# Attention with layer norms: TensorE's order laid out in blocks of four steps, second products over 512 columns, transposed maxima in the t banks, and a last batch that stays on the chip

## The edit

TensorE's and ScalarE's programs go forward in blocks of four steps. In a block TensorE issues the same eight plain and eight shifted score products, and two second products of 512 columns in place of four halves; what else a block needs (transposes, projections, output products) stands at its head. Transposes of the maxima take banks of `t_ps`. The output product of a batch becomes one product with `wo` over 512 columns (`mixed_heads`), a copy by ScalarE, an addition of x by GpSimd and four products of 256 columns, where there were eight. The last batch's sums stay in SBUF: its denominators are spread by products with `den_sel`, and its heads multiplied from there (`first_dens`, `last_heads`).

```diff
 LEAD = 16
-PV_LAG = 4
-FIRST, LAST = -22, STAGES * STEPS + 9 * STEPS
+BLOCK = 4
+FIRST, LAST = -24, STAGES * STEPS + 9 * STEPS
...
 def query_at(at):
-    return prepared_at(at, -8, 2, -15)
+    return prepared_at(at, -8, 4, -16)
 
 
 def key_at(at):
-    return prepared_at(at, -8, 4, -13)
+    return prepared_at(at, -7, 0, -12)
 
 
 def value_at(at):
-    return prepared_at(at, -7, 2, -11)
+    return prepared_at(at, -7, 4, -8)
 
 
 def maxima_at(at):
-    return stage_at(at, -1, 3)
+    return stage_at(at, -1, 4)
+
+
+def mixed_at(at):
+    b = batch_at(at, 6, 4)
+    return b if b != BATCH - 1 else None
+
+
+def first_dens_at(at):
+
+    return at == (STAGES - 1) * STEPS
 
 
 def out_at(at, half):
-    b = batch_at(at, 6 + half, 6)
+    b = batch_at(at, 7 + half, 4 - 4 * half)
     return b if b != BATCH - 1 else None
 
 
...
+def shifted_uses():
+
+    kinds = []
+    for at in range(FIRST, LAST, BLOCK):
         if maxima_at(at) is not None:
-            here.append("maxima")
-        if out_at(at, 0) is not None or out_at(at, 1) is not None:
-            here.append("out")
-        if score_step(at) is not None:
-            here += ["score", "score"]
-        for kind in here:
-            kinds.append(kind)
-            before.append(count.get(kind, 0))
-            count[kind] = count.get(kind, 0) + 1
-    return kinds, before
+            kinds.append("maxima")
+        for step in range(at, at + BLOCK):
+            if shifted_step(step) is not None:
+                kinds += ["shifted", "shifted"]
+    return kinds
...
-                if (b := batch_at(at, 5, 0)) is not None and b == BATCH - 1:
-                    for n in range(2):
-                        sp.wait_ge(o_out_done[n], (b + 1) * 16)
-                    sp.dma_start(last_att[:, 1, :], o_scr[b & 1, :, :, :, HD, :].rearrange("q j a c -> (q j a) c").unsqueeze(0)
-                                 .to_broadcast([HD, HEADS, SEQ])).then_inc(last_den_in, 16)
-                    sp.dma_start(last_att[:, 0, :], o_scr[b & 1, :, :, :, 0:HD, :].rearrange("q j a d c -> d (q j a) c")) \
-                        .then_inc(last_att_in, 16)
-                elif b is not None:
+                if (b := batch_at(at, 5, 0)) is not None and b < BATCH - 1:
...
+            def t_bank(kind):
+                n = next(t_uses)
+                assert T_KINDS[n] == kind
+                if n >= T_BANKS:
+                    pe.wait_ge(p_ready if T_KINDS[n - T_BANKS] == "shifted" else maxima_read, T_BEFORE[n - T_BANKS] + 1)
+                return n % T_BANKS
...
-            def weighted_values(m, c, half):
-                if half == 0:
-                    if c == 0:
-                        pe.wait_ge(v_staged, m + 1)
-                        if m == 0:
-                            pe.wait_ge(w_read, 3)
-                        if m % 2 == 0 and m:
-                            pe.wait_ge(o_read, m // 2)
-                    pe.wait_ge(p_ready, (m * TILES + c + 1) * GH)
-                cols = slice(SEQ // 2 * half, SEQ // 2 * half + SEQ // 2)
+            def weighted_values(chunk):
+                if not 0 <= chunk < STAGES * TILES:
+                    return
+                m, c = divmod(chunk, TILES)
+                if c == 0:
+                    pe.wait_ge(v_staged, m + 1)
+                    if m == 0:
+                        pe.wait_ge(w_read, 3)
+                        pe.wait_ge(wf_wo_in, 2 * 16)
+                    if m % 2 == 0 and m:
+                        pe.wait_ge(o_read, m // 2)
+                pe.wait_ge(p_ready, (m * TILES + c + 1) * GH)
                 for j in range(GH):
-                    mm = pe.matmul(o_ps[32 * j:32 * j + 32, cols], v_slot[:, m % V_SLOTS, c, j, :],
-                                   probs[:, c, j // 2, j % 2, cols],
-                                   start=(c == 0 and m % 2 == 0 and half == 0),
-                                   stop=(c == TILES - 1 and m % 2 == 1 and half == 1))
-                if half == 1:
-                    mm.then_inc(pv_done, 1)
+                    mm = pe.matmul(o_ps[32 * j:32 * j + 32, :], v_slot[:, m % V_SLOTS, c, j, :], probs[:, c, j // 2, j % 2, :],
+                                   start=(c == 0 and m % 2 == 0), stop=(c == TILES - 1 and m % 2 == 1))
+                mm.then_inc(pv_done, 1)
...
             def transposed_maxima(m):
-                bank = ring_bank("maxima")
+                bank = t_bank("maxima")
                 pe.wait_ge(msplit, (m + 1) * MSPLIT_STEPS)
-                pe.transpose(r_ps[0:6 * MAXIMA, bank, 0:P // 2].bitcast(bf16),
+                pe.transpose(t_ps[0:6 * MAXIMA, bank, 0:P // 2].bitcast(bf16),
                              max_parts[:, :, :, :].rearrange("p h a m -> p (h a m)"), ident_b[:, :]).then_inc(maxima_full, 1)
+
+            def mixed_heads(b):
+                bank = ring_bank("mixed")
+                pe.wait_ge(att_ready, b + 1)
+                pe.matmul(r_ps[:, bank, :], wo[:, :], att_n[:, :], start=True, stop=True).then_inc(mixed_full, 1)
+
+            def first_dens():
+                bank = ring_bank("dens")
+                pe.wait_ge(o_read, STAGES // 2 - 1)
+                pe.matmul(r_ps[:, bank, :], den_sel[:, :], o_sum[:, 0, :], start=True, stop=True).then_inc(last_dens_full, 1)
+
+            def last_x(t):
+                pe.matmul(r_ps[:, t, 0:2 * D], x_all[:, BATCH - 1, P * t:P * t + P], w_x[:, :, :].rearrange("p a d -> p (a d)"),
+                          start=True, stop=False)
+
+            def last_heads(t, q):
+                if q == 1 and t == 0:
+                    pe.wait_ge(last_tile_ready, 1)
+                else:
+                    pe.wait_ge(last_att_ready, 1 + q * t)
+                mm = pe.matmul(r_ps[:, t, 0:2 * D], last_att[:, q, P * t:P * t + P], w_last[:, q, :],
+                               start=False, stop=(q == 1))
+                if q == 1:
+                    mm.then_inc(last_z_full, 1)
 
             def layer_out(b, half):
                 bank = ring_bank("out")
                 if half == 0:
-                    pe.wait_ge(att_ready, b + 1)
+                    pe.wait_ge(x_mixed_ready, b + 1)
                 for i in range(2):
                     ts = slice(P * (2 * half + i), P * (2 * half + i) + P)
-                    out = r_ps[:, bank, 2 * D * i:2 * D * i + 2 * D]
-                    pe.matmul(out, att_n[:, ts], w_att[:, :, :].rearrange("p a d -> p (a d)"), start=True, stop=False)
-                    mm = pe.matmul(out, x_all[:, b, ts], w_x[:, :, :].rearrange("p a d -> p (a d)"),
-                                   start=False, stop=True)
+                    mm = pe.matmul(r_ps[:, bank, 2 * D * i:2 * D * i + 2 * D], x_mixed[:, ts],
+                                   w_x[:, :, :].rearrange("p a d -> p (a d)"), start=True, stop=True)
                 mm.then_inc(z_full, 1)
...
-            for at in range(FIRST, LAST):
+            def score(step, h):
+                if score_step(step) is not None:
+                    scores(score_step(step), h)
+
+            def shifted(step, h):
+                if shifted_step(step) is not None:
+                    shifted_scores(step, h)
+
+            for at in range(FIRST, LAST, BLOCK):
+                if (n := maxima_at(at)) is not None:
+                    if n == 0:
+                        pe.wait_ge(setup_g, SETUP_ALL)
+                    transposed_maxima(n)
                 if (b := query_at(at)) is not None:
                     projected(b, wq)
                 if (b := key_at(at)) is not None:
                     projected(b, wk)
                 if (b := value_at(at)) is not None:
                     values(b)
-                if (n := maxima_at(at)) is not None:
-                    if n == 0:
-                        pe.wait_ge(setup_g, SETUP_ALL)
-                    transposed_maxima(n)
+                if (b := mixed_at(at)) is not None:
+                    mixed_heads(b)
+                if first_dens_at(at):
+                    first_dens()
                 for half in range(2):
                     if (b := out_at(at, half)) is not None:
                         layer_out(b, half)
-                ahead, now = score_step(at), shifted_step(at)
-                if ahead is not None:
-                    scores(ahead, 0)
-                if now is not None:
-                    shifted_scores(now, 1)
-                    shifted_scores(now, 0)
-                if ahead is not None:
-                    scores(ahead, 1)
-                chunk, half = divmod(at - PV_LAG, 2)
-                if 0 <= chunk < STAGES * TILES:
-                    weighted_values(*divmod(chunk, TILES), half)
-                if at == -9:
+                late = (at - BLOCK) // PAIRS
+                shifted(at, 1)
+                score(at, 0)
+                shifted(at, 0)
+                score(at, 1)
+                score(at + 1, 0)
+                shifted(at + 1, 1)
+                weighted_values(late)
```

(192 more changed lines are left out.)

60 lines of the change are left out of this document (33 added, 27 removed).

## What the kernel has to compute

```python
# x: 16 x 512 x 128 float32; 16 heads of 8 columns
xq, xk = rope(x @ wq.T), rope(x @ wk.T)
xv = x @ wv.T
scores = einsum('bqhd,bkhd->bhqk', xq, xk) / sqrt(8)
out = einsum('bhqk,bkhd->bqhd', softmax(scores), xv)
x = layernorm(x + out @ wo.T)
x = layernorm(x + x @ sign(weight).T)
```

## Baseline

| | |
|---|---|
| time, median of 3 | 770.92 us (770.51 to 771.18) |
| time of the profiled execution | 770.83 us, span 768.8 us |
| PE, TensorE's matmuls, busy | 729.6 us, 95% |
| DVE, VectorE, busy | 661.2 us, 86% |
| ACT, ScalarE, busy | 613.8 us, 80% |
| POOL, GpSimd, busy | 387.4 us, 50% |

### One profiled run, no edit

One profiled execution on the slowest core, in us unless ns is written; L12 is line 12 of the kernel. 1 busy time (PEld: TensorE's weight loads), 2 busy tenths in 40 slices (PEclk: granted clock), 3 DMA queues, 4 the chain that ended last, 5 costly groups with the idle time before them and its releaser, 6 DMA issues.

```text
span 768.8 us, 18555 instructions
## 1 busy us (share of the span) xinstructions
PE 729.6 (95%) x6670; PEld 245.7 (32%) x6670; DVE 661.2 (86%) x1119; ACT 613.8 (80%) x1204; POOL 387.4 (50%) x674
## 2 busy tenths in 40 slices
PE   3789999999999999999999999999999999999992
PEld 1222233333333333333333333333333333323241
DVE  4589998998999898999989899989989998998804
ACT  0149998988889797988889798888989888898970
POOL 4277264654737365573827456382746548312222
PEclk8569999999999999999999999999999999999996
DMA  6533545353444445444445535444553543442202
GB/s 215 147 111 99 152 116 154 104 177 94 134 137 131 152 121 166 120 148 109 126 139 137 165 108 159 105 117 138 143 166 103 176 111 99 134 116 56 60 16 68
DMA packets 78827, 96.70 MB, mean 126 GB/s; under 512 B 15376, under 2 KB 49936, under 8 KB 78736
## 3 DMA queue, kind: packets, MB, share of 16 engines
q1 hardware_dynamic: 78736, 95.52, 44.1%
HBM read 47.55 MB, written 39.29 MB: 113 GB/s over the span
## 4 chain that ended last, share of the span: by engine, by line
PE 86%; DVE 8%; DMA 3%; issue 1%; POOL 1%; SPq 0%; ACT 0%; POOLq 0%; DVEq 0%
PE o_ps L469 34%; PE r_ps L455 22%; PE t_ps L446 14%; DVE neg_max L668 7%; PE r_ps L480 5%; PE r_ps L502 4%; PE r_ps L503 3%; PE r_ps L485 2%; PE r_ps L492 1%; DMA last_att<-o_scr 1%; DMA qk_swap<-qk_raw 1%; DMA qk_slot<-qk_scr 0%; DMA qk_scr<-parts 0%; DMA wq<-wq_t 0%; PE r_ps L510 0%
## 5 line engine op out<-in xcount | busy, mean ns | idle before, releaser
L668 DVE TENSOR_REDUCE neg_max<-r_ps 128x1 f32<-128x512 f32 x1024 | 622.9, 678 | 69.4 <-PE r_ps L455 69.3
L582 ACT ACTIVATE probs<-t_ps 128x512 f32<-128x512 f32 x1024 | 551.1, 597 | 21.8 <-PE t_ps L446 10.4
L455 PE MATMUL r_ps<-qk_slot 48*128 48x512 bf16 x1024 | 323.9, 391 | 14.3 <-DMA qk_slot<-qk_scr 13.0
L469 PE MATMUL o_ps<-probs,v_slot 128*32 128x256 f32 x4096 | 326.3, 391 | 4.6 <-issue 4.6
L446 PE MATMUL t_ps<-qk_slot 51*128 51x512 bf16 x1024 | 306.8, 383 | 0.0
L455 PEld LDWEIGHTS r_ps<-qk_slot 48*128 48x128 bf16 x1024 | 73.6, 94 | 237.7 <-DVE neg_max L668 123.4
L469 PEld LDWEIGHTS o_ps<-probs,v_slot 128*32 128x32 f32 x4096 | 81.5, 108 | 185.0 <-issue 144.2
L825 POOL TENSOR_TENSOR sq<-z 128x512 f32<-128x512 f32 x30 | 31.2, 1039 | 130.1 <-ACT z L612 130.1
L772 POOL CAST max_parts<-neg_max 128x16 bf16<-128x16 f32 x64 | 12.6, 197 | 123.1 <-DVE neg_max L668 123.1
L446 PEld LDWEIGHTS t_ps<-qk_slot 51*128 51x128 bf16 x1024 | 62.0, 94 | 9.8 <-ACT probs L582 4.5
L612 ACT COPY z<-r_ps 128x512 f32<-128x512 f32 x30 | 17.6, 587 | 49.7 <-PE r_ps L503 49.7
(11 more groups left out here) (81 smaller groups left out, 387.0 us busy)
## 6 DMA issues: line engine op xcount, KB each, us to landing
qk_slot<-qk_scr SPq DMA_DIRECT2D x256, 128.0 KB, 3.6
qk_scr<-parts SPq DMA_DIRECT2D x32, 384.0 KB, 3.0
qk_scr<-parts SPq DMA_DIRECT2D x32, 256.0 KB, 3.1
o_scr<-o_sum SPq DMA_DIRECT2D x32, 256.0 KB, 2.1
qk_swap<-qk_raw SPq DMA_DIRECT2D x30, 256.0 KB, 3.7
x_all<-x_t SPq DMA_DIRECT2D x16, 256.0 KB, 2.8
qk_scr<-parts SPq DMA_DIRECT2D x32, 128.0 KB, 3.1
att<-o_scr SPq DMA_DIRECT2D x15, 256.0 KB
```

The lines of the kernel that those rows point to most:

```text
L455: pe.matmul(r_ps[:, ring_bank("score"), :], qk_slot[rows, m % SLOTS, 0, u, P * c:P * c + P], qk_slot[rows, m % SLOTS, 1, u, :], start=True ...
L469: mm = pe.matmul(o_ps[32 * j:32 * j + 32, cols], v_slot[:, m % V_SLOTS, c, j, :], probs[:, c, j // 2, j % 2, cols], start=(c == 0 and m % ...
L582: act.activation(probs[:, c, u, h, :], t_ps[:, n % T_BANKS, :], ACT.Exp, scale=SCALE).then_inc(p_ready, 1)
L668: dve.tensor_reduce(neg_max[:, m % 3, h, u, c:c + 1], r_ps[:, next(score_banks), :], AX.X, ALU.max, negate=True).then_inc(s_read, 1)
```

## A guess before measuring

The prediction took TensorE's order to bound the middle, with VectorE the floor close below. From 770.9 us it took 25 for the middle and 7 for the end: 739 us, range 720 to 764.

## On the chip

Change in run time: +1.7%.

The changed kernel takes 781.97 us, median of four runs (780.9 to 789.14), against 770.71 us beside it: 1.0166 times as long, with an interval of 1.0105 to 1.0228. The profiled execution spans 780.8 us, before 768.8 us. The prediction was 739 us and faster.

A forecast was written before the change was run, and what follows sets the result against it.

The forecast's parts named there:

- TensorE's order bounds the middle: Middle of the kernel: TensorE shows 99.42 us of work in 100, VectorE, the floor close below, 91.15.
- The gain from fewer and wider matmuls: TensorE, each batch: 1.6 us from joined second products, 0.86 from the output product; 2.5 us a batch, 38 over 15.5 batches.
- its deduction of a third: Middle: lumpier deliveries and work at a block's head delay scores, so two thirds of 38 us are counted, 25 us.
- The gain at the end: End: store of 2.02 us and reload of 6.13 leave, replacements take about 2; some 7 us gained with issue times.
- the term for GpSimd: Each batch: GpSimd, like ScalarE, takes on one more pass and has room; no time was counted for it.
- the 0.86 us forecast for the output product: TensorE, each batch: four matmuls of 0.43 us go, one of about 0.86 comes, saving another 0.86 us.
- The other side that the prediction named against itself: Shifted scores wait about 0.7 us in each of 64 stages: 45 us lost against 32 gained, 784 us; slower had chance 0.11.

## Afterwards

### Why the prediction was wrong

The prediction was 739 us; the changed kernel took 782.0, the kernel before 770.7. The main cause of the loss is where the change put the work that depends on GpSimd, not the blocks. The output product stands two steps behind `att_n`, GpSimd's product that divides the sums of a batch, where it stood four, and the rotation of queries and keys starts three steps later, with the exchange of halves by DMA four steps later. With the output product alone moved one block later the kernel took 755.4 us, with the rotation alone put back 761.9, with both 735.3. These two placements therefore cost 46.7 us, against the 35 us that the rest of the change gains over the 770 us before. A second proof from the other side: the old kernel, with nothing changed but its output product (and the copies of it) two steps sooner, took 790.1 us, 20 us more than as it was, and TensorE waited 15.4 us for `att_n`, where it had waited 0.

How a wait of 1.9 us comes to cost more: TensorE works through its program in order. In the changed kernel the product waits at the head of a block (28.1 us in 15 batches), the scores behind it come late, and VectorE, with at most four banks in hand, runs dry (around 342 us it stood idle for 2.97 us behind a TensorE wait of 2.23). Behind that wait TensorE was granted 1.2 GHz in place of 2.4, and a second product took 1.93 us in place of 1.06. With two thrown-away products ahead of each wait, which kept TensorE at work, the clock stayed at 1.00 and the kernel took 771.6 us: about 10 us of the loss are the clock. The Trainium skill, page "TensorE: Matmul & The Clock Gate", Part 1, says of this clock that "the default state is throttled, and activity releases the throttle"; the traces here agree in part: the granted clock was 0.50 from 344.2 to 347.4 us, behind the stop, and 0.98 from 347.4 to 350.0, after TensorE had been back at work; but in the kernel before it was 0.50 from 26 to 50 us, although TensorE shows 21.85 us of work in these 24.

The second placement works through the queues. The exchange of halves was asked for two steps before its use, where it had been three, and took 4.8 us to land, before 3.7. GpSimd stood 70.8 us for it (7.9 before), 16.2 of them at the start. Its rotated parts came late, the DMA queue stood 89.6 us for them (before 49.6), and the rows of maxima that the shifted scores need stand behind them in that queue. With only the output product moved, TensorE waited 15.7 us for those rows; with the rotation back too, 1.2 us, and the queue's wait for the rotated parts fell from 73.3 to 18.6 us.

Point by point:

- That TensorE's order bounds the middle, close above VectorE, was right. In the kernel with both placements mended (product one block later, rotation back), VectorE shows 573 us of work in 600 and the waits for scores are 28.4 us.
- The gain from fewer and wider matmuls was right in size. A second product of 512 columns takes 0.99 us on the chain, where two halves took 0.57 each: 0.15 us saved, not the 0.10 forecast, 16 times a batch. With both placements mended, 14 batches took 587.9 us, before 615.8: 27.9 us saved, 2.0 a batch, where the forecast was 2.5 before its deduction of a third and 1.6 after it.
- The gain at the end, forecast at 7 us, was 7.1 us: 31.7 us from the last `att_n` to the end, before 38.8. The store and the reload of 8 us are gone, as forecast, but that the size fits is partly luck. On the changed kernel's chain, what follows the last second product took 5.1 us up to the squares of the last norm (768.10 to 773.20), not the 2 forecast:

```profile
768.10 1.06 PE r_ps L554 x4
769.16 0.23 PE t_ps L657 x2
...
769.42 0.97 DVE last_rcp L811
770.41 0.29 DVE last_att L814
770.71 2.49 DVE last_rcp L811 x3
773.20 0.29 DVE last_sq L820
```

Before the change that stretch took 11.8 us (748.95 to 760.74). Two copies, a multiplication and a product around the store and the reload left the chain too:

```profile
748.98 0.59 ACT o_sum L622
...
758.57 0.46 POOL last_att_n L833
...
759.08 1.23 PE r_ps L565 x2
...
760.34 0.38 ACT last_z L630
...
760.74 0.70 DVE last_sq L701
```

- The step that failed is the term for GpSimd, put at nothing. The prediction took a third, 13 us, off TensorE's saving for lumpy delivery, as work at a block's head that delays scores, and said that GpSimd has room. It counted what each engine does in a batch (GpSimd is busy 325.7 us of 600 in the middle of the kernel before) and never asked how long before its use each operand is ready: the diff moves the steps of the projections, of the rotation and of the output product, and those numbers were not read against GpSimd's place in the order. A busy share says nothing of when one result comes. In place of nothing the runs show 46.7 us for the two placements. The deduction itself was near what the blocks cost: by the 0.15 us measured and the 0.86 us forecast for the output product, 14 batches could have saved about 46 us (an estimate), and with both placements mended 27.9 were saved, three fifths.
- The other side that the prediction named against itself, 784 us through transposes and exponentials sharing three t banks, met the time and not the cause. With the transposes back in the ring the kernel took 777.1 us, about 5 us less, and still waited 25.3 us for `att_n`.

What stays open: of the 46.7 us only the 10 us of the clock are parted from the waits themselves, and that by a kernel in which other waits had grown (14.0 us for the rows of maxima, 5.1 in the changed kernel), so the 10 us are probably a lower figure. Within the second placement, the projections, the exchange and the rotation were put back together, and which of them matters most is not shown.

### What to carry to other kernels

When a change lays out anew the order of an engine that works in order, list for every moved operation the distance to the producer of its operand on the other engines, and compare it with how late that producer ends; two steps less cost 20 us in the old kernel, without any other change to the order. A producer engine with a low busy share can still be late, since its own order and its waits for DMAs set when a result comes. When a change with several placements disappoints, move the waiting consumer and the late producer one at a time and then together: here the two effects, 26.6 and 20.1 us, added up to 46.7, and showed that the idea of the change was worth 35 us.

### What the runs showed of the hardware

- A stop of TensorE of 2.23 us was followed by a stretch at 1.2 GHz (granted clock 0.50 from 344.2 to 347.4 us) that began only after TensorE had gone back to work at full clock: the first product behind the wait, at a granted clock of 1.00 from 342.73 to 343.80 us, took 1.10 us, and the second product two microseconds later 1.93 us in place of 1.06.
- Products whose results are thrown away, put into the waits, kept the granted clock at 1.00 in the middle (0.95 without them) and paid for themselves: 30 products more, 10.4 us less.
- The exchange of halves within SBUF, 256 KB, took 4.8 us to land at the median where it was issued just ahead of a group of reloads, and 3.7 us in its old place; with both placements mended it was 3.7 us again.
